# A gated graph cell on one core: chunks of ten batches in place of chunks of eight, and the last output in two parts

## What was changed

A chunk now has ten batches, 500 columns and five gathers; there are 48 of these, and then four chunks of eight, 52 in all. Five tiles of u and h^T do not fit one bank, so each half of them lies in two banks, with three tiles and two. The copies of h^T, the copy of u and the subtraction that makes u_lo therefore take two instructions, one for each bank. A pair has 1000 columns, which is 31 blocks of 32 and 8 left over; the last 8 are stored by four small transfers of their own. The items come in two transfers, of which the second waits until VectorE has cleared the rows behind the first, and the index is copied by eight instructions instead of four. The last chunk forms z in two halves, in ps_z and in a bank of ps_uh, and the arithmetic, the transpose and the stores of the last pair follow in two parts. The chunks outside the loop are twelve instead of eight.

```diff
@@ -30,11 +30,15 @@
     B, N = items.shape
     V, H = emb.shape
-    CB = 8
+    CB = 10
     CT = CB * N
-    NCH = B // CB
     CTILES = CB // 2
+    NCH = 52
+    BIG = 48
+    SMALL_CT = 8 * N
     NP = NCH // 2
+    BIG_B = BIG * CB
     PTILES = 2 * CTILES
     RING = 4
     HALF = 64
...
+    def squares_of(batches, tiles):
+        return batches.rearrange("(k s n) (b i) (d q j) -> k s q i (n b) d j", s=2, n=tiles, b=2, d=2, q=2)
+    A_big = squares_of(A[0:BIG_B], PTILES)
+    A_small = squares_of(A[BIG_B:B], 8)
+    NB = SMALL_CT * 2 // SQ
+    FULL = 2 * CT // SQ
+    LEFT = 2 * CT - FULL * SQ
+    EARLY, LATE = slice(0, SMALL_CT // SQ), slice(SMALL_CT // SQ, NB)
+    def blocks_of(pairs):
+        return pairs.rearrange("k (tb t) (hq h) -> k hq t tb h", t=SQ, h=SQ)
+    tokens_big = out[0:BIG_B].rearrange("(k b) i f -> k (b i) f", b=2 * CB)
+    out_big = blocks_of(tokens_big[:, 0:FULL * SQ, :])
+    out_left = tokens_big[:, FULL * SQ:2 * CT, :].rearrange("k t (hq h) -> k hq t h", h=SQ)
+    out_small = blocks_of(out[BIG_B:B].rearrange("(k b) i f -> k (b i) f", b=16))
...
+    def tiles_of(c):
+        return 4 if isinstance(c, int) and c >= BIG else CTILES
+    def banks_of(tiles):
+        return [(0, 3, 0), (1, 2, 3)] if tiles == CTILES else [(0, 2, 0), (1, 2, 2)]
+    def stored(k):
+        return 64 * k + 64 * BIG // 2 if isinstance(k, int) and k > BIG // 2 else 128 * k
...
+        def u_bank(c, h, n, g):
+            width = tiles_of(c) * N
+            src = ps_uh[:, :, 0:2 * n * N].rearrange("p (s h) (d t) -> p s h d t", h=2, d=2)[:, :, h, :, :]
+            def at(to):
+                return to[:, :, 0:2 * width].rearrange("p d (s t) -> p s d t", s=2)[:, :, :, g * N:(g + n) * N]
+            return src, at
+        def store_square(eng, k, hq, blocks=slice(0, NB)):
+            at = hq * SQ
+            if number(k) and k >= BIG // 2:
+                rows = out_small[k - BIG // 2:k - BIG // 2 + 1, hq, :, blocks, :].rearrange("k t tb h -> (k t) tb h")
+                eng.dma_start(rows, oT[at:at + SQ, blocks, :]).then_inc(out_stored, 16)
+            else:
+                rows = out_big[bass.ds(k, 1), hq, :, :, :].rearrange("k t tb h -> (k t) tb h")
+                eng.dma_start(rows, oT[at:at + SQ, 0:FULL, :]).then_inc(out_stored, 16)
+                left = out_left[bass.ds(k, 1), hq, :, :].rearrange("k t h -> (k t) h")
+                eng.dma_start(left, oT[at:at + LEFT, FULL, :]).then_inc(out_stored, 16)
...
-            sp.dma_start(items_sb[:, :], items_rows).then_inc(items_in, 16)
+            sp.dma_start(items_sb[0:2 * BIG, :], items[0:BIG_B].rearrange("(p g) i -> p (g i)", g=CTILES)).then_inc(items_in, 16)
+            sp.wait_ge(last_zeroed, 1)
+            sp.dma_start(items_sb[2 * BIG:2 * NCH, 0:4 * N], items[BIG_B:B].rearrange("(p g) i -> p (g i)", g=4))\
+              .then_inc(items_in, 16)
...
             sp.wait_ge(outT_done, NP)
+            for hq in range(4):
+                store_square(sp, NP - 1, hq, EARLY)
+            sp.wait_ge(outT_done, NP + 1)
             for hq in range(2):
-                store_square(sp, NP - 1, hq)
-            sp.wait_ge(out_stored, 64 * (NCH // 2))
+                store_square(sp, NP - 1, hq, LATE)
+            sp.wait_ge(out_stored, stored(NP) + 64)
...
+            def turn_banks(c, to):
+                tiles = tiles_of(c)
+                for h, n, g in banks_of(tiles):
+                    src = ps_uh[:, :, 2 * n * N:3 * n * N].rearrange("p (s h) t -> p s h t", h=2)[:, :, h, :]
+                    dst = to[:, 0:2 * tiles * N].rearrange("p (s t) -> p s t", s=2)[:, :, g * N:(g + n) * N]
+                    last = act.activation(dst, src, ACT.Copy)
+                return last
             def split_h(c, par):
                 act.wait_ge(agg_done, c + 1)
                 if not (number(c) and c < 2):
                     act.wait_ge(z_done, c - 1)
-                dst = hT_hi[par][:, :].rearrange("p (b t) -> p b t", b=4)
-                act.activation(dst, ps_uh[:, :, 2 * P2:3 * P2], ACT.Copy).then_inc(hT_hi_made, 1)
+                turn_banks(c, hT_hi[par]).then_inc(hT_hi_made, 1)
             def copy_h(c, par):
                 act.wait_ge(agg_done, c + 1)
                 if not (number(c) and c < 2):
                     act.wait_ge(d_made, c - 1)
-                dst = hT[par][:, :].rearrange("p (b t) -> p b t", b=4)
-                act.activation(dst, ps_uh[:, :, 2 * P2:3 * P2], ACT.Copy).then_inc(hT_copied, 1)
+                turn_banks(c, hT[par]).then_inc(hT_copied, 1)
             def split_u(c, par):
                 act.wait_ge(agg_done, c + 1)
                 if not (number(c) and c < 2):
                     act.wait_ge(z_done, c - 1)
-                src = ps_uh[:, :, 0:2 * P2].rearrange("p b (d t) -> p b d t", d=2)
-                dst = u_hi[par][:, :, :].rearrange("p d (b t) -> p b d t", b=4)
-                act.activation(dst, src, ACT.Copy).then_inc(u_hi_made, 1)
+                for h, n, g in banks_of(tiles_of(c)):
+                    src, at = u_bank(c, h, n, g)
+                    last = act.activation(at(u_hi[par]), src, ACT.Copy)
+                last.then_inc(u_hi_made, 1)
...
+                if number(c) and c + 1 >= NCH:
+                    half = ct // 2
+                    act.activation(z_sb[par][:, 0:half], ps_z[:, 0:half], ACT.Sigmoid).then_inc(z_made, 1)
+                    act.wait_ge(z_done, c + 2)
+                    act.activation(z_sb[par][:, half:ct], ps_uh[:, 0, half:ct], ACT.Sigmoid).then_inc(z_made, 1)
+                else:
+                    act.activation(z_sb[par][:, 0:ct], ps_z[:, 0:ct], ACT.Sigmoid).then_inc(z_made, 1)
             chunks(act, step)
-            act.wait_ge(outT_done, NP)
+            act.wait_ge(outT_done, NP + 1)
             for hq in range(2, 4):
-                store_square(act, NP - 1, hq)
+                store_square(act, NP - 1, hq, LATE)
...
+            dve.memset(items_sb[2 * BIG:128, :], 0).then_inc(last_zeroed, 1)
             body = items_f[:].rearrange("p g e (q j) -> p (g e q) j", q=2)
             dve.memset(body[:, :, PART:SQ], SKIP).then_inc(items_zeroed, 1)
             dve.wait_ge(ident_made, 2)
             squares = ident[:, :].rearrange("p (Q j) -> p Q j", j=SQ)
-            dve.wait_ge(items_in, 16)
+            dve.wait_ge(items_in, 32)
...
             for pairs in (slice(0, 1), slice(1, NP)):
                 for s in range(2):
                     half = slice(s * HALF, s * HALF + HALF)
-                    dve.tensor_copy(idx_all[half, :].rearrange("p (k x g) -> p k x g", x=2, g=CTILES)[:, pairs],
-                                    ps_uh[half, 0, 0:B].rearrange("p (g k s x) -> p s k x g", g=CTILES, s=2, x=2)[:, s, pairs])\
-                       .then_inc(idx_made, 1)
+                    for at, tiles in ((0, slice(0, 4)), (1, slice(4, 5))):
+                        to = idx_all[half, :].rearrange("p (k x g) -> p k x g", x=2, g=CTILES)[:, pairs, :, tiles]
+                        turned = ps_uh[half, at, :].rearrange("p (g n) -> p g n", n=128)[:, 0:tiles.stop - tiles.start, 0:2 * NCH]
+                        dve.tensor_copy(to, turned.rearrange("p g (k s x) -> p s k x g", s=2, x=2)[:, s, pairs]).then_inc(idx_made, 1)
+            dve.memset(o_sb[:, 2 * CT:(FULL + 1) * SQ], 0.0).then_inc(o_zeroed, 1)
...
             def split_u(c, par):
                 dve.wait_ge(u_hi_made, c + 1)
-                src = ps_uh[:, :, 0:2 * P2].rearrange("p b (d t) -> p b d t", d=2)
-                hi = u_hi[par][:, :, :].rearrange("p d (b t) -> p b d t", b=4).bitcast(fp32)
-                dst = u_lo[par][:, :, :].rearrange("p d (b t) -> p b d t", b=4)
-                dve.tensor_tensor(dst, src, hi, ALU.subtract).then_inc(u_lo_made, 1)
+                for h, n, g in banks_of(tiles_of(c)):
+                    src, at = u_bank(c, h, n, g)
+                    last = dve.tensor_tensor(at(u_lo[par]), src, at(u_hi[par]).bitcast(fp32), ALU.subtract)
+                last.then_inc(u_lo_made, 1)
...
+            def finish_halves(c, par):
+                for s, blocks in enumerate((EARLY, LATE)):
+                    at = slice(s * SMALL_CT // 2, s * SMALL_CT // 2 + SMALL_CT // 2)
+                    dve.wait_ge(z_made, c + 1 + s)
+                    dve.tensor_tensor(e_sb[par][:, at], d_sb[par][:, at], z_sb[par][:, at], ALU.mult).then_inc(e_made, 1)
+                    dve.wait_ge(e_made, c + 1 + s)
+                    to = s * SMALL_CT + par * SMALL_CT // 2
+                    dve.tensor_tensor(o_sb[:, to:to + SMALL_CT // 2], e_sb[par][:, at], n_sb[par][:, at], ALU.add).then_inc(o_made, 1)
+                    dve.wait_ge(o_made, c + 1 + s)
+                    if s == 0:
+                        dve.wait_ge(out_stored, stored(NP - 1))
+                    dve.transpose(oT[:, blocks, :].rearrange("p tb h -> p (tb h)"),
+                                  o_sb[:, blocks.start * SQ:blocks.stop * SQ]).then_inc(outT_done, 1)
...
```

(104 more changed lines are left out.)

52 lines of the change are left out of this document (24 added, 28 removed).

## The program it belongs to

```python
B, N, H, V = (512, 50, 128, 12500)
hidden = emb[items]                                   # (512, 50, 128)
input_in = jnp.matmul(A[:, :, :n], hidden @ w_in.T + b_in) + b_iah
input_out = jnp.matmul(A[:, :, n:], hidden @ w_out.T + b_out) + b_oah
inputs = jnp.concatenate([input_in, input_out], axis=2)
gi = inputs @ w_ih.T + b_ih
gh = hidden @ w_hh.T + b_hh
i_r, i_i, i_n = jnp.split(gi, 3, axis=2)
h_r, h_i, h_n = jnp.split(gh, 3, axis=2)
resetgate = jax.nn.sigmoid(i_r + h_r)
inputgate = jax.nn.sigmoid(i_i + h_i)
newgate = jnp.tanh(i_n + resetgate * h_n)
return newgate + inputgate * (hidden - newgate)
```

## The kernel as it stood

| | before |
|---|---|
| time, median of 3 runs | 453.74 us (453.62 to 453.82) |
| time of the profiled execution | 453.73 us |
| its span | 451.9 us |
| TensorE matmul, busy | 439.5 us (97%), 3200 instructions |
| TensorE weight load, busy | 412.4 us (91%) |
| VectorE busy | 375.9 us (83%), 644 instructions |
| ScalarE busy | 207.8 us (46%), 424 instructions |
| GpSimd busy | 259.8 us (57%) |
| mean share of the 16 DMA engines: A and the output / the gather | 38.0% / 14.5% |
| items, one transfer, issue to landing | 2.4 us |
| mean granted clock of TensorE | 0.994 of full speed |

### One profiled run, no edit

How to read it: one execution, slowest core, us unless ns; L and a number is a source line. 1 busy time by engine, 2 the same in 40 slices (tenths; PEclk the granted TensorE clock), 3 DMA queues, 4 the chain that set the end, 5 groups by cost and what they waited for, 6 DMA issues and landing times.

```text
span 451.9 us, 10671 instructions
## 1 busy us (share of the span) xinstructions
PE 439.5 (97%) x3200; PEld 412.4 (91%) x3200; DVE 375.9 (83%) x644; ACT 207.8 (46%) x424; POOL 259.8 (57%) x266
## 2 busy tenths in 40 slices
PE   7899999999999999999999999999999999999992
PEld 6699999999999999999999999999999999999992
DVE  6878898888889888889888888988888988888873
ACT  2355445445435445544544544544454454455441
POOL 5777777565566555756556655655655665564000
PEclk9999999999999999999999999999999999999997
DMA  5545556655645555555555554555655465555105
GB/s 110 78 77 88 86 89 89 99 89 85 91 71 87 88 92 83 92 81 74 90 90 90 89 88 76 82 87 93 89 84 85 71 94 87 90 88 84 24 14 73
DMA packets 218289, 37.49 MB, mean 83 GB/s; under 512 B 213538, under 2 KB 215204, under 8 KB 218276
## 3 DMA queue, kind: packets, MB, share of 16 engines
q1 hardware_dynamic: 205744, 23.10, 38.0%
q0 software_dynamic: 8192, 13.15, 14.5%
q10 hardware_dynamic: 4340, 1.09, 1.1%
HBM read 27.85 MB, written 13.11 MB: 91 GB/s over the span
## 4 chain that ended last, share of the span: by engine, by line
PE 95%; DVE 1%; DMA 1%; issue 1%; POOL 0%; ACT 0%; POOLq 0%; DVEq 0%
PE ps_z L660 23%; PE ps_r L660 23%; PE ps_in L660 18%; PE ps_uh L645 14%; PE ps_hn L660 8%; PE ps_r L667 5%; PE ps_in L667 2%; PE ps_z L667 1%; DMA h_nat<-in_L_rec_emb_dram,idx_all 1%; DMA items_sb<-in_r_items_dram 1%; PE ps_in L625 0%; POOL h_nat L298 0%; DVE idx_all L425 0%; PE ps_uh L608 0%; DVE oT L494 0%
## 5 line engine op out<-in xcount | busy, mean ns | idle before, releaser
L298 POOL DMA_INDIRECT h_nat<-in_L_rec_emb_dram,idx_all x256 | 257.2, 1005 | 153.4 <-PE ps_uh L645 82.4
L373 ACT ACTIVATE r_sb<-ps_r 128x400 f32<-128x400 f32 x64 | 32.3, 505 | 192.4 <-PE ps_r L667 192.4
L645 PE MATMUL ps_uh<-AT,h_nat 64*128 64x150 f32 x1024 | 83.8, 289 | 1.3 <-DMA h_nat<-in_L_rec_emb_dram,idx_all 1.3
L557 DVE SCALAR_TENSOR_TENSOR t_sb<-ps_hn,bhn_sb,r_sb 128x400 f32<-128x400 f32 x64 | 39.4, 615 | 44.4 <-ACT r_sb L373 44.4
L645 PEld LDWEIGHTS ps_uh<-AT,h_nat 64*128 64x128 f32 x1024 | 74.9, 186 | 1.5 <-DMA h_nat<-in_L_rec_emb_dram,idx_all 1.5
L533 DVE TENSOR_TENSOR u_lo<-ps_uh,u_hi 128x800 fp32r<-128x800 f32 x64 | 62.8, 981 | 0.1
L352 ACT ACTIVATE u_hi<-ps_uh 128x800 fp32r<-128x800 f32 x64 | 55.1, 861 | 0.0
L660 PE MATMUL ps_in<-u_hi,C_hi 128*128 128x400 f32 x128 | 51.0, 398 | 0.0
L382 ACT ACTIVATE n_sb<-p_sb 128x400 f32<-128x400 f32 x64 | 34.5, 539 | 31.2 <-DVE p_sb L564 31.2
L524 DVE TENSOR_TENSOR hT_lo<-hT,hT_hi 128x400 fp32r<-128x400 f32 x64 | 36.8, 575 | 12.6 <-ACT hT L343 10.9
L667 PE MATMUL ps_z<-rs_bd,v_rows 64*128 64x200 f32 x128 | 45.5, 355 | 0.0
(11 more groups left out here) (100 smaller groups left out, 989.4 us busy)
## 6 DMA issues: line engine op xcount, KB each, us to landing
out_dram<-oT SPq DMA_DIRECT2D x126, 100.0 KB
A_sq<-in_r_A_dram SPq DMA_DIRECT2D x252, 39.1 KB
h_nat<-in_L_rec_emb_dram,idx_all POOLq DMA_INDIRECT x256, 3.3
w_ih_sb<-in_L_rec_w_ih_dram ACTq DMA_DIRECT2D x1, 384.0 KB, 3.6
out_dram<-oT ACTq DMA_DIRECT2D x2, 100.0 KB
w_hh_sb<-in_L_rec_w_hh_dram ACTq DMA_DIRECT2D x1, 192.0 KB, 4.0
A_sq<-in_r_A_dram ACTq DMA_DIRECT2D x4, 39.1 KB
items_sb<-in_r_items_dram SPq DMA_DIRECT2D x1, 100.0 KB, 2.4
```

What stands on the lines that cost most here:

```text
L298: pool.indirect_dma_start(out=h_nat[j][:, t, :], out_offset=None, in_=emb, in_offset=bass.IndirectOffsetOnAxis(ap=idx_all[:, at:at + 1], a ...
L373: act.activation(r_sb[par][:, :], ps_r[:, 0:CT], ACT.Sigmoid).then_inc(r_made, 1)
L557: dve.scalar_tensor_tensor(out=t_sb[par][:, :], in0=ps_hn[:, 0:CT], scalar=bhn_sb[:, 0:1], in1=r_sb[par][:, :], op0=ALU.add, op1=ALU.mult) ...
L645: last = pe.matmul(uh[:, g % 2], h_nat[j][rows, g, :], AT[j // 2][rows, :, at:at + 2, 0:PART], start=True, stop=True)
```

## Measured

New time over old: 0.9954, so close to no change.

The kernel takes 451.5 us (451.0 to 452.66) where the one before takes 453.8 us in the same comparison. The ratio is 0.9954, with a 95% interval of 0.9944 to 0.9964: 0.5% or 2.1 us faster. The forecast was 446.5 us with a range of 443.5 to 450.5, so the way was right and the size was not.

What follows compares the result with a forecast made beforehand. The prediction took TensorE, busy 97% of the span, to bound the kernel. Its terms: 453.7 - 9.8 (mid-kernel) + 4.5 (start) - 2.0 (end) = 446.4 us; it predicted 446.5 us, range 443.5 to 450.5.

Steps and rivals of the forecast that it cites:

- TensorE bounds mid-kernel, and the other engines stay hidden: Mid-kernel: TensorE, 97% busy, waits for no other engine; VectorE at 83% and ScalarE at 46% busy stay hidden.
- The strongest way to the other side: Mid-kernel: VectorE or ScalarE fall behind, TensorE waits some 0.3 us a chunk, giving 458 us; chance of slower 0.05.
- A chunk of ten takes 8.12 us, so 9.8 us are gained: Mid-kernel: 5.63 us of columns, 0.62 fixed and about 1.87 make 8.12; all chunks take 416.4 us against 426.2.
- the prediction's two sizes: Mid-kernel: a chunk takes 6.66 us with eight batches and 8.12 us with ten.
- The start costs 4.5 us more: Start: later items, a fifth gather, index copies, a larger first aggregation and a lower clock together add 4.5 us.
- the fifth gather: Start: the first aggregation waits for its chunk's last gather; gathers go 1.3 us apart, so one more adds 1.3 us.
- The items' second transfer: Start: it leaves only after VectorE has cleared its rows, near 2.6 us, so the items come 2 us later.
- Two more index copies and a larger first aggregation: Start: the copies ahead of the gathers and the larger aggregation together add 0.7 us.
- its granted clock fell: Start: TensorE's longer idle time may lower its clock for a while, costing 0.5 us.
- The end gains 2 us: End: last transpose and arithmetic before it work on half the columns, half the output is already stored; about 2 us less.

## Afterwards

### Why the prediction was wrong in its size

The main cause of the outcome, 451.5 us where 453.8 was before: in mid-kernel, from the first chunk's first row product (a short product that adds row sums of A) to the last chunk's, the change gains 7.9 us, because twelve chunks fewer save twelve times the fixed part of a chunk; the longer start takes 7.85 us of it back; what is left is mostly the 1.2 us of the end. These are the spans of the profiled executions, which differ by 1.3 us; the medians differ by 2.3.

**TensorE bounds mid-kernel, and the other engines stay hidden: right.** After the change TensorE waits for no other engine there, although the copies of u and h^T take two instructions. VectorE is busy for 82% and ScalarE for 47% of the span, nearly as before. The strongest way to the other side, that they fall behind, did not come.

**A chunk of ten takes 8.12 us, so 9.8 us are gained: the mechanism was right, the size was not.** It takes 8.17 us. The prediction let the 27 gate products grow by their columns at 2.4 GHz, 0.417 ns a column, and kept the rest of their stretch, 0.62 us, fixed; that made 6.25 us, and the trace shows 6.35. The rest is not fixed. With TensorE alone at work, and with all engines at work, two products of 500 columns start 228 ns apart, of 400 columns 183 and of 300 columns 138: 0.45 ns a column and some 3 ns a product. Less than was thought is a start's cost, and more is the column's. From 6.655 us at eight batches and 8.173 at ten, a batch costs 0.76 us and a chunk 0.58 us whatever its width, where the prediction's two sizes imply 0.82. Four more chunks in the changed kernel, at the same pace, cost 2.2 to 2.6 us, which is 0.56 to 0.66 each. Between the same two products of the first and the last chunk, 7.9 us are gained instead of 9.8. Of these 7.9 only 7.0 are the lengths of the chunks (twelve times 0.58). The rest is mostly a matter of where the stretch is cut: the first chunk's two additional batches are aggregated and partly multiplied ahead of it, and the start pays for them.

The Trainium skill, page "TensorE: Matmul & The Clock Gate", section "Wait — 56ns, not 53.3ns?", gives the distance of back-to-back products as the columns at 2.4 GHz and a fixed 2.5 ns. That fixed part agrees with the 3 ns here. The column's part does not: an estimate by both parts of the page is 169 ns at 400 columns and 211 at 500, against 183 and 228 measured with these fp32r operands, and the measurement decides.

**The start costs 4.5 us more: this is the step that failed most.** It costs 7.85 us. Its parts, from the timelines of the two kernels (the first aggregation is the first product with gathered rows):

| part of the start | before, us | after, us | difference |
|---|---|---|---|
| items at VectorE | 3.25 | 5.42 | +2.17 |
| from there to the first gather | 3.71 | 4.21 | +0.50 |
| to the fifth gather (before: the fourth) | 4.04 | 5.83 | +1.79 |
| to the first aggregation | 3.60 | 3.47 | -0.13 |
| to the first row product | 6.07 | 9.59 | +3.52 |

The items' second transfer was sized well (2 us expected), and the fifth gather nearly (1.3 us expected; the first ones also went 1.5 us apart instead of 1.3). Two more index copies and a larger first aggregation were given 0.7 us: the 0.50 of the second row are mostly VectorE's work on wider tiles ahead of the copies, 0.43 us, and the copies that the first gather waits for took 0.07 us more.

The last row is the miss. The chain ahead of it lengthened TensorE's idle time before the first aggregation from 1.3 to 3.6 us, and its granted clock fell from 1.00 to 0.50, where it stayed until about 25 us. The aggregation of 20 products took 2.87 us. The prediction had named this and given it 0.5 us. With 30 more small transposes in the idle time the clock read 1.00 behind it, the aggregation took 1.55 us, and the stretch to the first row product 6.72 instead of 9.59 us. So the clock is 2.9 of the 3.5 us in the profiled executions, and the wider first chunk 0.65. By the times it is less: the kernel with the 30 transposes took 450.2 us instead of 451.5, which is 1.3 us by the medians and 2.0 by the ratios. The profiled execution of the changed kernel had the lowest mean clock of its seven, 0.986, and the others 0.988 to 0.993.

That idle time, and not the wider chunk, is what lowers the clock is shown by the kernel before the change: without its 14 transposes TensorE stood idle for 3.2 us, its clock fell to 0.50, and the kernel took 455.4 us instead of 453.8. It is not the same in each execution there: by their times some paid nothing, one 3 us. The page "TensorE: Matmul & The Clock Gate" of the Trainium skill, section "What's actually happening", states that an idle TensorE falls back to 1.2 GHz; the traces here agree, with 1.00 before and 0.50 behind 3.6 us of idle time.

That the items set the start was tried too: with the items 1.2 us earlier the first aggregation began 1.3 us earlier. GpSimd began its first gather at 9.63 us, 1.00 us after the fourth of VectorE's eight index copies, which it waits for. In the kernel before it began 1.00 us after the second of four copies (5.96 and 6.96 us), for which it waits there, and the 1.00 us is the same in every other trace here. So the copies behind the one waited for did not hold it up.

**The end gains 2 us: it gained 1.2.** The last transpose has half the columns, but it ended 6.78 us after the last chunk's first row product where it was 6.81, because VectorE first had to finish and transpose the other half: its work from z on began 0.48 us sooner behind that row product, and took 2.68 us instead of 2.23. Only the stores behind it are shorter, 3.9 us instead of 5.0. With the end in one piece again the stretch from that row product to the end of the span took 11.83 us instead of 10.64. That kernel's time, 454.0 us, is 2.1 us by the ratios above the changed kernel's; its profile has 0.6 us of it at the start, and where the rest lies in executions without a profile is open.

The misses add up in the spans: 1.9 us in mid-kernel, 3.35 at the start and 0.8 at the end are the 6.0 us between the 7.3 forecast and the 1.3 of the profiled executions.

### What to carry to other kernels

Before widening the tiles of a kernel bound by TensorE, get the fixed part of a tile from two measured widths (a burst of unused products behind the last one gives them), and not from the columns at the full clock. Count what the first tile does to the start: all that the wider tile waits for lies open there, once, and here it took back nearly all of twelve saved hand-overs. And when a chain ahead of the first product grows, fill TensorE's idle time with work, or the low clock may be paid on top; here 30 more transposes, 3.3 us of them, were enough.

### What the runs showed of the hardware that was not expected

- TensorE's pace in mid-kernel can differ by 0.45% at a granted clock of 1.00 between kernels that differ in an unused buffer alone. The same kernel with 56 chunks took 450.5 us, and 452.4 us with an unused buffer of 176 bytes a partition ahead of most others; all chunks, wide and narrow, changed alike (8.138 to 8.175 us, 6.624 to 6.655 us). The place of the buffers is the only difference in the code, but the pair was not run again on one chip, and 52 chunks with the buffers where the quick kernel has them stayed at 8.167 us. Such a shift is as large as many a change, so two kernels whose buffers differ in size are compared with it in mind.
- At 200 columns the spacing of products is 111 ns, where 0.45 ns a column and 3 ns would be 93: below 300 columns something else bounds them. The transposes of the weights in the kernel before, with 128 columns, start 109 ns apart, so this bound hardly depends on the columns. What it is was not looked into.
- After 3.2 us of idle time the low clock did not cost the same from one execution to the next: the kernel before without its transposes took between 453.7 and 457.2 us, at mean clocks of 0.995 to 0.987. A start that leaves TensorE idle shows in the scatter of the times as well as in their median.
- The record of the granted clock can miss a slow stretch: with 30 more transposes it read 1.00 from 9 to 11 us, while nine products of 128 columns went 212 ns apart, against 109 ns before the change.
- A gather on GpSimd that waits for a copy on VectorE began 1.00 us after the end of that copy, before the change (5.96 to 6.96 us) as after it (8.63 to 9.63 us).
